# Modulation in six chunks inside the rope projections

## The chip, the cores and the metric

The kernel runs on one core of a Trainium2 chip. The metric is the device time of one execution in microseconds (us), as the median of several runs; lower is better.

## The reference

Two transformer layers over 2048 rows of 256 features (x, one batch). Each layer begins with a modulation: a vector c of 256 goes through silu and a product with a 256 x 1536 matrix, and the 1536 results are cut into six vectors of 256, namely shift, scale and gate for the attention half and for the feed-forward half.

```python
mod = (_silu(L0_c) @ L0_wmod).reshape(1, 6, 1, -1)
sa, ca, ga, sb, cb, gb = (mod[:, 0], mod[:, 1], mod[:, 2], mod[:, 3], mod[:, 4], mod[:, 5])
ga = (2 * (ga >= 0) - 1) * jnp.maximum(jnp.abs(ga), 0.25)
gb = (2 * (gb >= 0) - 1) * jnp.maximum(jnp.abs(gb), 0.25)
h = _layernorm(x) * (1 + ca) + sa
x = x + ga * _L0_attn_ref(h, wq, wk, wv, wo)
h = _layernorm(x) * (1 + cb) + sb
x = x + gb * _L0_ffn_ref(h, ...)
# the same again for layer 1, with its own c and wmod, a decay attention and a ternary ffn
```

The attention of layer 0 has 16 heads of 16; queries and keys are turned by a rope table before the causal softmax. All data are float32.

## The kernel before

The kernel is written engine by engine: each stage is a block with one program for each of TensorE, VectorE, ScalarE, GpSimd and SyncE, and semaphores order them. At the end of each stage `sem.clear()` (L65) clears its semaphores on GpSimd and passes a barrier of all engines. `Chain` (L75) orders VectorE's instructions among themselves: `did` counts an instruction, `link` also waits for it.

The stages in order: `modulation` (L175), `rope_front` (L447), `rope_attention` (L814), the routed feed-forward, the decay layer, the ternary feed-forward. The 2048 rows are 16 tiles of 128 rows, in four groups of four.

`modulation` loads both weight matrices (`wm`, 1.5 MB each), the unit matrix `ident` and all of x on SyncE's queue. VectorE spreads silu(c) over 128 columns (`scb`), so that TensorE's product gives each of the 1536 results on all 128 partitions (L223, three PSUM banks for a layer). VectorE picks the shift and scale results onto their partitions (a product with `ident` and a reduction, L244 and L252, into `mods`), takes the signs of the gate results (L248), ScalarE their magnitudes (L213), and VectorE joins them to `gates` (L257). It does all of both layers before the stage ends. Only layer 0's first scale and shift are read in `rope_front`.

`rope_front` begins with a block that normalizes the first group: statistics (L123, L126), root on ScalarE (L139), `xn` (L133), eight transposes on TensorE (L145), and scale and shift into `hT` (ScalarE L167 for one half, VectorE L171 for the other). Beside it GpSimd sets constant parts of `kst` (L503, two memsets) and `vg` (L504, L505) and casts two masks. Then four turns, a block and a clear each. In a turn TensorE projects each tile on queries and keys (L563, a pair of PSUM banks used in turn), each pair of tiles on values (L568), and transposes the turned tiles (L555); VectorE turns each tile by the rope table (L523, L525, L528), and between the tiles normalizes the next group; ScalarE copies the values out. From the second turn on ScalarE and VectorE also split the previous group's transposed parts in two (L279, L284), and SyncE stores them and loads them back in another layout. A fp32 matmul shows as two records in the trace.

The order in `rope_attention` is computed ahead by a planner and is fixed; it begins with matmuls of x on TensorE (L1106) that need no other engine.

Of the kernel before, what the change touches and what calls it, by code (L numbers as in the profile page):

```python
# [17 lines left out]
F32 = mybir.dt.float32  # L18
# [154 lines left out]


def modulation(nc, bank, x, ident, eps, mods, gates, ins):  # L175

    with ExitStack() as c:
        sb = lambda n, s: c.enter_context(nc.sbuf_tensor(f"mod_{n}", s, F32))  # L180
        cT = sb("cT", [P, 2, KD])
        scT = sb("scT", [P, 2, KD])
        scb = sb("scb", [P, 2, KD, P])
        ones = sb("ones", [P, P])
        wm = sb("wm", [P, 2, KD, 6 * D])
        own = sb("own", [P, 2, 2 * 2 * KD, P])
        mag = sb("mag", [P, 2, 2, D])
        sgn = sb("sgn", [P, 2, 2, D])
        sem = Stage(nc, c, "mod", "c", "wm0", "wm1", "ident", "x", "silu", "rep", "row", "signed", "abs", "vec")

        gate_at = ((1, 0), (2, D))
        own_at = ((0, 0, 4), (1, D, 2), (2, 0, 2))

        with nc.Block() as block:
            @block.sync
            def _(sp):
                for l in range(2):
                    sp.dma_start(cT[:, l, :], ins[f"c{l}"]).then_inc(sem["c"], 16)
                for l in range(2):
                    sp.dma_start(wm[:, l], ins[f"wmod{l}"]).then_inc(sem[f"wm{l}"], 16)  # L200
                    if l == 0:
                        sp.dma_start(ident[:], ins["ident"]).then_inc(sem["ident"], 16)
                sp.dma_start(x[:], ins["x"]).then_inc(sem["x"], 16)
                sp.wait_ge(sem["x"], 16)

            @block.scalar
            def _(a):
                a.wait_ge(sem["c"], 32)
                nc.scalar.activation(scT[:], cT[:], ACT.Silu).then_inc(sem["silu"], 1)
                for l in range(2):  # L210
                    a.wait_ge(sem["signed"], l + 1)
                    for n, (b, at) in enumerate(gate_at):
                        last = nc.scalar.activation(mag[:, l, n, :], bank[3 * l + b][:, at:at + D], ACT.Abs, scale=2.0)  # L213
                last.then_inc(sem["abs"], 1)

            @block.tensor
            def _(pe):
                pe.wait_ge(sem["rep"], 1)
                for l in range(2):
                    pe.wait_ge(sem[f"wm{l}"], 16)  # L220
                    for b in range(3):
                        for k in range(KD):
                            mm = nc.tensor.matmul(bank[3 * l + b][:], scb[:, l, k, :],  # L223
                                                  wm[:, l, k, b * 2 * D:(b + 1) * 2 * D],
                                                  start=(k == 0), stop=(k == KD - 1))
                        mm.then_inc(sem["row"], 1)

            @block.vector
            def _(v):
                chain = Chain(v, sem["vec"])  # L230
                nc.vector.memset(eps[:], LN_EPS)
                chain.link(nc.vector.memset(ones[:], 1.0))
                v.wait_ge(sem["silu"], 1)
                for l in range(2):
                    for k in range(KD):
                        last = nc.vector.tensor_scalar(scb[:, l, k, :], ones[:], scT[:, l, k:k + 1], None, ALU.mult)
                last.then_inc(sem["rep"], 1)
                v.wait_ge(sem["ident"], 16)
                for l in range(2):
                    done = 0  # L240
                    for b, at, blocks in own_at:
                        v.wait_ge(sem["row"], 3 * l + b + 1)
                        src = bank[3 * l + b][:, at:at + blocks * P].rearrange("p (n q) -> p n q", q=P)
                        chain.did(nc.vector.tensor_tensor(own[:, l, done:done + blocks, :], src,  # L244
                                                          ident[:].unsqueeze(1).to_broadcast([P, blocks, P]), ALU.mult))
                        done += blocks
                    for n, (b, at) in enumerate(gate_at):
                        last = nc.vector.tensor_scalar(sgn[:, l, n, :], bank[3 * l + b][:, at:at + D], 0.0, 0.5,  # L248
                                                       ALU.is_ge, ALU.subtract)
                    last.then_inc(sem["signed"], 1)  # L250
                    chain.settle()
                    chain.link(nc.vector.tensor_reduce(mods[:, l].rearrange("p a b k -> p (a b k)"), own[:, l], AX.X,  # L252
                                                       ALU.add))
                    nc.vector.tensor_scalar(mods[:, l, :, 1, :], mods[:, l, :, 1, :], 1.0, None, ALU.add)
# [2241 lines left out]
```

## Time and profile before

| | |
|---|---|
| median of 3 runs | 1470.86 us (1467.09 to 1483.21) |
| the profiled execution | 1479.27 us, of it 1477.5 us span |
| TensorE matmuls busy | 1390.7 us (94%) |
| VectorE busy | 944.0 us (64%) |
| ScalarE busy | 749.7 us (51%) |
| GpSimd busy | 429.8 us (29%) |
| DMA | 60.38 MB, mean 41 GB/s |

Busy time of an engine is the sum of its instructions over the whole span; what one stage waits for is seen in the timeline of that stage. PEclk is the granted TensorE clock as a share of full speed.

### The profile page before, as it was taken

The numbers are of one execution on the slowest core, as the hardware profiler recorded it, in microseconds if no ns is written. First come the engines' busy times: TensorE is split into PE (matmuls) and PEld (weight loads), VectorE is DVE, ScalarE is ACT, GpSimd is POOL, SyncE is SP. The second block draws the span as 40 slices with busy tenths as digits, with TensorE's granted clock in tenths as the row PEclk, the third lists the DMA queues.
The fourth block names the chain that finished last, engine by engine and source line by source line (L and its number), as shares of the span: only waits on it lengthen the run. The fifth ranks groups of instructions, "written<-read, shape, count | busy, mean of one in ns | idle before, by whom it ended". The sixth has DMA issues, their size and how long they took to land. (4 is left out here: it accounts for less than half of the span.)

```text
span 1477.5 us, 27022 instructions
## 1 busy us (share of the span) xinstructions
PE 1390.7 (94%) x10502; PEld 1044.9 (71%) x10502; DVE 944.0 (64%) x1569; ACT 749.7 (51%) x1449; POOL 429.8 (29%) x380
## 2 busy tenths in 40 slices
PE   3789999999999989789999999999999999999998
PEld 1455444444444545558899998999899898999887
DVE  5789888978888667653535354453665747546564
ACT  1123578868778852334544545354453534433564
POOL 3200001011100111203625436063551625434343
PEclk8899999989999999989999999999999999999999
DMA  4144100201100001020000101001120110202000
GB/s 179 57 162 141 50 2 25 64 2 44 46 1 2 3 23 39 0 93 1 8 33 16 51 15 51 4 19 44 30 65 16 37 44 30 61 1 86 29 29 30
DMA packets 32403, 60.38 MB, mean 41 GB/s; under 512 B 6291, under 2 KB 16788, under 8 KB 30228
## 3 DMA queue, kind: packets, MB, share of 16 engines
q1 hardware_dynamic: 32276, 58.64, 12.1%
q8 instruction: 85, 1.39, 0.4%
q14 instruction: 42, 0.34, 0.1%
HBM read 42.63 MB, written 15.73 MB: 39 GB/s over the span
## 5 line engine op out<-in xcount | busy, mean ns | idle before, releaser
L962 DVE TENSOR_REDUCE ra_pm<-psum 128x2 f32<-128x1024 f32 (+3 forms) x320 | 325.1, 1061 | 53.2 <-PE psum L1043 28.3
L1019 ACT ACTIVATE ra_prob<-psum 128x512 f32<-128x512 f32 (+3 forms) x640 | 298.5, 538 | 100.1 <-PE psum L1073 94.6
L1091 PE MATMUL psum<-ra_prob,vg 128*32 128x256 f32 (+2 forms) x2176 | 166.2, 394 | 0.5 <-POOL ra_prob L942 0.5
L96 PE MATMUL psum<-h1h,ahead_wh 128*128 128x512 f32 x384 | 160.7, 418 | 5.4 <-PEq L72 4.8
L1043 PE MATMUL psum<-kst,qst 48*128 48x512 f32 (+3 forms) x882 | 155.0, 407 | 4.2 <-DVE ra_pm L962 3.1
L98 PE MATMUL psum<-h1h,ahead_wl 128*128 128x512 f32 x384 | 151.4, 394 | 0.0
L97 PE MATMUL psum<-h1l,ahead_wh 128*128 128x512 f32 x384 | 150.4, 392 | 0.0
L1073 PE MATMUL psum<-qst,kst 50*128 50x512 f32 (+3 forms) x640 | 130.2, 426 | 4.1 <-ACT ra_prob L1019 1.7
L1043 PEld LDWEIGHTS psum<-kst,qst 48*128 48x128 f32 x882 | 77.1, 187 | 76.0 <-DVE ra_pm L962 34.2
L2108 DVE TENSOR_TENSOR x<-x,psum 128x512 f32<-128x512 f32 x56 | 38.3, 686 | 130.8 <-PE psum L98 130.7
L2008 POOL TENSOR_TENSOR da_ssum<-da_ssum,fe_upd 128x512 f32<-128x512 f32 x64 | 84.8, 1324 | 125.6 <-ACT fe_upd L1761 125.6
L2011 POOL TENSOR_TENSOR da_ogl<-fe_xn,da_ogh 128x512 fp32r<-128x512 f32 x64 | 84.9, 1327 | 115.9 <-ACT da_ogh L1773 115.8
L1746 ACT ACTIVATE v_all<-psum 128x512 f32<-128x512 f32 x128 | 76.1, 598 | 74.1 <-PE psum L98 74.1
L942 POOL TENSOR_SCALAR_AFFINE_SELECT ra_prob<-ra_prob 128x512 f32<-128x512 f32 x64 | 41.9, 656 | 233.6 <-ACT ra_prob L1019 233.4
L1746 ACT ACTIVATE ahead_h<-psum 128x512 f32<-128x512 f32 x64 | 38.2, 597 | 129.5 <-PE psum L98 129.5
L1073 PEld LDWEIGHTS psum<-qst,kst 50*128 50x128 f32 x640 | 59.4, 187 | 58.9 <-ACT ra_prob L1019 44.2
L1880 PE MATMUL psum<-ahead_xn,attn 128*128 128x128 f32 x512 | 96.7, 276 | 2.3 <-DVE ahead_xn L2081 2.3
L1091 PEld LDWEIGHTS psum<-ra_prob,vg 128*32 128x32 f32 x2176 | 47.9, 108 | 64.8 <-ACT ra_prob L1019 31.0
L2099 DVE TENSOR_TENSOR fe_xn<-fe_aT,ahead_h 128x512 f32<-128x512 f32 x64 | 57.2, 893 | 56.9 <-ACT fe_aT L1757 27.2
L1746 ACT ACTIVATE attn<-psum 128x512 f32<-128x512 f32 x64 | 38.5, 601 | 107.9 <-PE psum L98 107.9
L1883 PE MATMUL psum<-da_qd,da_state 128*128 128x128 f32 x480 | 92.8, 275 | 0.0
L2072 DVE SCALAR_TENSOR_TENSOR da_state<-da_state,ahead_kbdec,psum 128x128 f32<-128x128 f32 x240 | 83.1, 346 | 8.2 <-PE psum L1866 1.9
(247 smaller groups left out, 3104.5 us busy)
## 6 DMA issues: line engine op xcount, KB each, us to landing
qk_parts<-part SPq DMA_DIRECT2D x16, 512.0 KB, 4.8
ahead_raw<-in_wpair SPq DMA_DIRECT2D x8, 1024.0 KB, 5.6
kst<-qk_parts SPq DMA_DIRECT2D x96, 64.0 KB, 2.3
qst<-qk_parts SPq DMA_DIRECT2D x96, 64.0 KB, 2.3
mod_wm<-in_wmod SPq DMA_DIRECT2D x2, 1536.0 KB, 7.8
ternary<-da_tout SPq DMA_DIRECT2D x24, 128.0 KB, 1.9
fe_wo<-in_wo SPq DMA_DIRECT2D x9, 256.0 KB, 3.0
x<-in_x SPq DMA_DIRECT2D x1, 2048.0 KB, 13.7
```

Source lines behind the costliest of these rows:

```text
L96: nc.tensor.matmul(out, a[0], b[0], start=start, stop=False)
L97: nc.tensor.matmul(out, a[0], b[1], start=False, stop=False)
L98: return nc.tensor.matmul(out, a[1], b[0], start=False, stop=stop)
L962: nc.vector.tensor_reduce(pm[:, s % 2, t, 2 * pr:2 * pr + 2, p], bank.whole[:, banks[0]:banks[0] + 2, 0:w], AX.X, ALU.max).then_inc(sem["r ...
L1019: nc.scalar.activation(prob[:, b % NB, h, off:GN], bank[entry[-1][h % 2]][:, off:GN], ACT.Exp, scale=float(DK) ** -0.5).then_inc(sem["exp" ...
L1043: last = nc.tensor.matmul(out[hh][:, 0:w], qst[on, gi % 2, pr, cq * GN + t * P:cq * GN + (t + 1) * P], kst[on, gi % 2, pr, p * GN:p * GN + ...
L1073: nc.tensor.matmul(out[hh][:, off:GN], kst[on, gi % 2, pr, kb * P:(kb + 1) * P], qst[on, gi % 2, pr, cq * GN + off:(cq + 1) * GN], start=T ...
L1091: last = nc.tensor.matmul(AV[h * VW:(h + 1) * VW, on], vg[:, gi % 2, kb, h, :], prob[:, b % NB, h, on], start=(kb == 0), stop=(kb == GT * ...
L1746: nc.scalar.activation(dst, src, f, scale=scale).then_inc(sem["evac"], 1)
L1880: last = nc.tensor.matmul(out, v[:, b, h * D1:(h + 1) * D1], smask[:, n % 2, t, :], start=True, stop=(b == 0))
L1883: last = nc.tensor.matmul(out, state[:, b, :], qd[:, b * P:(b + 1) * P], start=False, stop=True)
L2011: nc.gpsimd.tensor_tensor(ogs[1][:, h, cols(j)], og[:, n % 2, :], ogs[0][:, h, cols(j)].bitcast(F32), ALU.subtract).then_inc(sem["ogl"], 1)
```

## The change

The separate stage `modulation` is gone. A class `Modulation` cuts the two weight matrices into six chunks of 512 columns (three for a layer; `CHUNKS`), each loaded into space that the attention uses later only (parts of `attn` and of `feed`). `rows` is TensorE's product for one chunk, `magnitude` ScalarE's and `take` VectorE's part of it. Chunk 0, which has the scale and shift that the first normalization needs, is done in the first block of `rope_front`; chunks 1, 2, 3 and 4 in the middle of turns 0 to 3 (`rows` between the second and the third tile's projection, in bank 2, which the fourth tile's projection then waits for), chunk 5 at the end of turn 3.

x is loaded by groups instead of at once, each with a semaphore of its own. SyncE issues the first group, `wqk`, `cos`, `sin`, `wv`, then the other groups and chunks 1 to 5, then the masks. ScalarE's queue issues c, chunk 0 and `ident`. GpSimd keeps `vg` in the first block; the two memsets of `kst` move into turns 0 and 1, the casts of the masks into turn 1. Two clears come in behind the last turn, for the semaphores of the modulation and of the loads; the clear of the old stage goes. In the diff, the removal of `modulation` and of the old loads (both printed above) and some lines around are left out.

```diff
+CHUNKS = [(0, 0), (0, 1), (0, 2), (1, 0), (1, 1), (1, 2)]
+CHUNKS_IN = ((1,), (2,), (3,), (4, 5))
+GATE_OF = {1: 1, 2: 2, 4: 3, 5: 4}
...
+class Modulation:
...
+        self.wm = [flat(attn[:, b * GT:(b + 1) * GT, :]) for b in range(3)]
+        self.wm += [feed.aT[:], flat(feed.upd[:]), flat(feed.xn[:])]
+        self.banks = [bank[2]] * 5 + [bank[0]]
...
+    def load(self, eng, ins, n):
+        l, b = CHUNKS[n]
+        eng.dma_start(self.wm[n], ins[f"wmod{l}"][:, :, b * 2 * D:(b + 1) * 2 * D]).then_inc(self.sem[f"wm{n}"], 16)
...
+    def rows(self, pe, n):
+        l = CHUNKS[n][0]
+        pe.wait_ge(self.sem["rep"], l + 1)
+        pe.wait_ge(self.sem[f"wm{n}"], 16)
+        for k in range(KD):
+            mm = self.nc.tensor.matmul(self.banks[n][:], self.scb[:, l, k, :], self.wm[n][:, k, :],
+                                       start=(k == 0), stop=(k == KD - 1))
+        mm.then_inc(self.sem["row"], 1)
...
+    def magnitude(self, a, n):
+        l, b = CHUNKS[n]
+        a.wait_ge(self.sem["signed"], GATE_OF[n])
+        if n > 1:
+            a.wait_ge(self.sem["read"], n)
+        self.nc.scalar.activation(self.mag[:], self.banks[n][:, (b - 1) * D:b * D], ACT.Abs, scale=2.0)\
+            .then_inc(self.sem["abs"], 1)
...
+    def take(self, v, chain, n):
+        nc, (l, b) = self.nc, CHUNKS[n]
+        v.wait_ge(self.sem["row"], n + 1)
+        if n:
+            v.wait_ge(self.sem["read"], n)
+        at, blocks = ((0, 4), (D, 2), (0, 2))[b]
+        src = self.banks[n][:, at:at + blocks * P].rearrange("p (n q) -> p n q", q=P)
+        chain.link(nc.vector.tensor_tensor(self.own[:, 0:blocks, :], src,
+                                           self.ident[:].unsqueeze(1).to_broadcast([P, blocks, P]), ALU.mult))
+        if b:
+            nc.vector.tensor_scalar(self.sgn[:], self.banks[n][:, (b - 1) * D:b * D], 0.0, 0.5, ALU.is_ge,
+                                    ALU.subtract).then_inc(self.sem["signed"], 1)
+        to = (self.mods[:, l, 0], self.mods[:, l, 1, 0, :], self.mods[:, l, 1, 1, :])[b]
+        if b == 0:
+            to = to.rearrange("p b k -> p (b k)")
+        chain.link(nc.vector.tensor_reduce(to, self.own[:, 0:blocks, :], AX.X, ALU.add))
+        if b != 1:
+            scale = self.mods[:, l, b // 2, 1, :]
+            last = nc.vector.tensor_scalar(scale, scale, 1.0, None, ALU.add)
+        if b:
+            v.wait_ge(self.sem["signed"], GATE_OF[n])
+            v.wait_ge(self.sem["abs"], GATE_OF[n])
+            last = nc.vector.scalar_tensor_tensor(self.gates[:, l, b - 1, :], self.mag[:], 0.5, self.sgn[:], ALU.max,
+                                                  ALU.mult)
+        last.then_inc(self.sem["read"], 1)
...
-                sp.wait_ge(sem["load"], 64)
+                def load_rows(g):
+                    sp.dma_start(rows(g), ins["x"][:, g * GT:(g + 1) * GT, :]).then_inc(loaded[f"x{g}"], 16)
+                load_rows(0)
+                sp.dma_start(wqk[:], ins["wqk"]).then_inc(loaded["wqk"], 16)
+                sp.dma_start(cos[:], ins["cos"]).then_inc(loaded["cos"], 16)
+                sp.dma_start(sin[:], ins["sin"]).then_inc(loaded["sin"], 16)
+                sp.dma_start(wv[:], ins["wv"]).then_inc(loaded["wv"], 16)
+                for g in range(1, GROUPS):
+                    load_rows(g)
+                    modulation.load(sp, ins, g)
+                modulation.load(sp, ins, 4)
+                modulation.load(sp, ins, 5)
+                sp.dma_start(mask_f[:], ins["mask"]).then_inc(loaded["mask"], 16)
+                sp.dma_start(idm_f[:], ins["halves"]).then_inc(loaded["mask"], 16)
...
+                chain = Chain(v, sem["vec"])
+                chain.did(nc.vector.memset(eps[:], LN_EPS))
+                chain.link(nc.vector.memset(modulation.ones[:], 1.0))
+                v.wait_ge(modulation.sem["silu"], 1)
+                modulation.repeat(0)
+                v.wait_ge(loaded["x0"], 16)
+                norm.vector(nc, v, chain, sem, rows(0))
+                modulation.repeat(1)
+                v.wait_ge(modulation.sem["ident"], 16)
+                modulation.take(v, chain, 0)
+                v.wait_ge(modulation.sem["read"], 1)
                 norm.modulate(nc, None, v, sem, hT, factor, shift)
...
+                for l in range(2):
+                    a.dma_start(modulation.cT[:, l, :], ins[f"c{l}"]).then_inc(modulation.sem[f"c{l}"], 16)
+                modulation.load(a, ins, 0)
+                a.dma_start(ident[:], ins["ident"]).then_inc(modulation.sem["ident"], 16)
+                for l in range(2):
+                    a.wait_ge(modulation.sem[f"c{l}"], 16)
+                nc.scalar.activation(modulation.scT[:], modulation.cT[:], ACT.Silu).then_inc(modulation.sem["silu"], 1)
                 norm.scalar_std(nc, a, sem)
+                a.wait_ge(modulation.sem["read"], 1)
                 norm.modulate(nc, a, None, sem, hT, factor, shift)
...
+                modulation.rows(pe, 0)
+                pe.wait_ge(modulation.sem["ident"], 16)
                 norm.tensor(nc, pe, sem)
...
                 chain = Chain(gp, sem["pool"])
-                for hh in range(2):
-                    chain.link(nc.gpsimd.memset(stacks.k[hh * 64 + 32:hh * 64 + 64].bitcast(F32), 1.0))
                 chain.link(nc.gpsimd.memset(stacks.vg[:], 0.0))
-                chain.link(nc.gpsimd.memset(stacks.vg[:, :, :, :, DK:DK + 1], 1.0))
-                gp.wait_ge(sem["mask"], 32)
-                chain.link(nc.gpsimd.tensor_copy(stacks.mask[:], mask_f[:]))
-                nc.gpsimd.tensor_copy(stacks.idm[:], idm_f[:])
+                nc.gpsimd.memset(stacks.vg[:, :, :, :, DK:DK + 1], 1.0)
...
+            chunk, end = CHUNKS_IN[g][0], CHUNKS_IN[g][1:]
+            QK = [bank[2], bank[3], bank[3], bank[2]]
...
+                        if t == 1:
+                            modulation.take(v, chain, chunk)
                         if t == 1 and not last:
+                            v.wait_ge(loaded[f"x{g + 1}"], 16)
                             norm.moments(nc, v, chain, sem, rows(g + 1))
                         if t == 2 and not last:
                             norm.normalize(nc, v, chain, sem, rows(g + 1))
...
+                                modulation.magnitude(a, chunk)
+                            if not last:
+                                norm.scalar_std(nc, a, sem)
                         a.wait_ge(sem["v"], i + 1)
...
+                        modulation.magnitude(a, n)
                     if not last:
...
                         for t in (2 * i, 2 * i + 1):
                             if i:
                                 turn_tile(t - 2)
+                            if t == 2:
+                                modulation.rows(pe, chunk)
+                                pe.wait_ge(sem["turned"], 2)
+                            if t == 3:
+                                pe.wait_ge(modulation.sem["read"], chunk + 1)
                             for k in range(KD):
...
                             for k in range(KD):
                                 mm = nc.tensor.matmul(bank[i][:, (t % 2) * D:(t % 2 + 1) * D],
...
+                        pe.wait_ge(sem["vcopy"], 1)
+                        modulation.rows(pe, n)
                     turn_tile(2)
...
+                        chain = Chain(gp, sem["pool"])
+                        chain.link(nc.gpsimd.memset(stacks.k[g * 64 + 32:g * 64 + 64].bitcast(F32), 1.0))
+                        if g == 1:
+                            gp.wait_ge(loaded["mask"], 32)
+                            chain.link(nc.gpsimd.tensor_copy(stacks.mask[:], mask_f[:]))
+                            nc.gpsimd.tensor_copy(stacks.idm[:], idm_f[:])
...
```

## Rows read from the trace of the kernel before

**Rows 1.** Timeline, modulation stage: start, length in us, engine, line, out<-in, count, [idle before].

```profile
1.71 0.43 SPq L200 DMA_DIRECT2D mod_wm<-in_wmod  x1
...
8.17 13.38 PE L223 MATMUL psum<-mod_wm,mod_scb 128*128 128x512 f32 x24 [8.17 <-DMA mod_wm<-in_wmod]
...
12.03 0.69 DVE L244 TENSOR_TENSOR mod_own<-psum,ident 128x512 f32<-128x512 f32 x1 [7.79 <-PE psum L223]
...
16.44 0.42 DVE L244 TENSOR_TENSOR mod_own<-psum,ident 128x256 f32<-128x256 f32 x1 [1.29 <-PE psum L223]
...
18.69 0.17 DVE L254 TENSOR_SCALAR mods<-mods 128x4 f32<-128x4 f32 x1
...
23.93 1.23 DVE L257 SCALAR_TENSOR_TENSOR gates<-mod_mag,mod_sgn 128x1024 f32<-128x1024 f32 x1
```

**Rows 2.** Windows, busy by engine, then PEclk, DMA share, GB/s.

```profile
5.00:10.00 5.00, 1.83 (x2) 0.84 (x3) 0.00 (x0) 0.00 (x0) 0.00 (x0) 1.00 1.00 416
```

**Rows 3.** The tile rf_xn, its writer: duration ns min/median/max, first and last start.

```profile
L133 DVE TENSOR_SCALAR rf_xn<-x,rf_mv,rf_rstd x16: 405/407/7091, 28.2 to 91.2; 128x256 f32<-128x256 f32 x16
```

**Rows 4.** Timeline from the first normalization to the start of turn 0.

```profile
25.77 13.93 POOL L503 MEMSET kst<- 32x8192 f32 x2 [25.26 <-POOLq L72]
...
25.81 1.40 DVE L123 BATCH_NORM_STATS2 rf_stats<-x 128x6 f32<-128x256 f32 x4 [0.66 <-PEq L72]
...
28.21 15.64 DVE L133 TENSOR_SCALAR rf_xn<-x,rf_mv,rf_rstd 128x256 f32<-128x256 f32 x4
39.76 3.55 POOL L504 MEMSET vg<- 128x4096 f32 x1
...
43.91 1.97 PE L145 MATMUL psum<-ident,rf_xn 128*128 128x128 f32 x8 [22.35 <-DVE rf_xn L133]
...
45.92 0.81 DVE L171 TENSOR_SCALAR rf_hT<-psum,mods 128x512 f32<-128x512 f32 x1 [2.06 <-PE psum L145]
...
47.44 5.66 PE L563 MATMUL psum<-rf_wqk,rf_hT 128*128 128x512 f32 x8 [1.56 <-PEq L72]
```

**Rows 5.** Groups by shape, 0 to 108 us: count, busy us, mean ns.

```profile
L248 DVE TENSOR_SCALAR mod_sgn<-psum 128x256 f32<-128x256 f32 x4 | 1.5, 414 | 0.0
```

**Rows 6.** Groups by shape, VectorE, 112 to 119 us.

```profile
L962 DVE TENSOR_REDUCE ra_pm<-psum 128x2 f32<-128x512 f32 x2 | 1.4, 694 | 0.2 <-PE psum L1053 0.2
L962 DVE TENSOR_REDUCE ra_pm<-psum 128x2 f32<-128x256 f32 x2 | 0.9, 426 | 1.0 <-PE psum L1053 1.0
```

**Rows 7.** Timeline, turn 0.

```profile
54.47 0.69 DVE L528 TENSOR_TENSOR rf_turned<-rf_straight,rf_crossed 128x512 f32<-128x512 f32 x1
...
55.10 1.88 PE L563 MATMUL psum<-rf_wqk,rf_hT 128*128 128x512 f32 x4
```

**Rows 8.** Timeline, turn 1.

```profile
64.19 3.67 PE L563 MATMUL psum<-rf_wqk,rf_hT 128*128 128x512 f32 x8 [1.01 <-PEq L72]
...
69.86 1.88 PE L563 MATMUL psum<-rf_wqk,rf_hT 128*128 128x512 f32 x4
...
70.42 0.69 DVE L528 TENSOR_TENSOR rf_turned<-rf_straight,rf_crossed 128x512 f32<-128x512 f32 x1
```

**Rows 9.** Timeline of TensorE, turn 3 and the start of the attention.

```profile
94.99 3.67 PE L563 MATMUL psum<-rf_wqk,rf_hT 128*128 128x512 f32 x8 [0.71 <-PEq L72]
...
108.14 3.67 PE L1106 MATMUL psum<-x,ident 128*128 128x512 f32 x8 [0.68 <-PEq L72]
```

**Rows 10.** Timeline across two clears in a row, behind the attention.

```profile
546.36 0.42 DVE L978 TENSOR_TENSOR attn<-psum,ra_rec 128x256 f32<-128x256 f32 x1
...
548.01 0.17 DVE L1393 MEMSET ff_ones<- 1x128 f32 x1 [1.23 <-PEq L72]
```

**Rows 11.** Windows, TensorE: length, busy, PEclk, DMA share, GB/s.

```profile
24.00:24.50 0.50, 0.00 (x0) 0.64 0.00 0
51.00:51.50 0.50, 0.50 (x2) 0.55 0.00 0
64.10:79.50 15.40, 13.60 (x56) 1.00 0.38 137
```

More of the change, by code:

```diff
@@ L172, in modulate @@
                                     ALU.mult, ALU.add).then_inc(sem["ln_hv"], 1)
[L175 to L254, printed above, removed]
-                v.wait_ge(sem["abs"], 1)
-                v.wait_ge(sem["signed"], 2)
-                nc.vector.scalar_tensor_tensor(gates[:], mag[:], 0.5, sgn[:], ALU.max, ALU.mult)
-        sem.clear()
@@ L450, in rope_front @@
+def rope_front(nc, bank, x, v_all, attn, stacks, feed, ident, eps, mods, gates, ins):
     with ExitStack() as c:
@@ L452, in rope_front @@
         norm = Norm(nc, c, "rf", ident, eps, bank[0:2])
+        modulation = Modulation(nc, c, bank, attn, feed, ident, mods, gates)
         hT = sb("hT", [P, KD, GN])
@@ L462, in rope_front @@
         mask_f = sb("mask_f", [P, 2, P])
-        sem = Stage(nc, c, "rf", *LN_SEMS, "load", "mask", "qk", "v", "turned", "vcopy", "pool")
+        sem = Stage(nc, c, "rf", *LN_SEMS, "qk", "v", "turned", "vcopy", "pool")
+        loaded = Stage(nc, c, "rl", *[f"x{g}" for g in range(GROUPS)], "wqk", "wv", "cos", "sin", "mask")
         heads = 2 * D // DK
@@ L518, in _ @@
                     chain = Chain(v, sem["vec"])
-                    if not first:
+                    if first:
+                        v.wait_ge(loaded["cos"], 16)
+                        v.wait_ge(loaded["sin"], 16)
+                    else:
                         stacks.low_parts(v, g - 1)
@@ L533, in _ @@
                             norm.normalize(nc, v, chain, sem, rows(g + 1))
+                    for n in end:
+                        modulation.take(v, chain, n)
                     if not last:
@@ L541, in _ @@
                     for i in range(GT // 2):
-                        if i == 1 and not last:
-                            norm.scalar_std(nc, a, sem)
+                        if i == 1:
+                            if CHUNKS[chunk][1]:
+                                modulation.magnitude(a, chunk)
+                            if not last:
+                                norm.scalar_std(nc, a, sem)
                         a.wait_ge(sem["v"], i + 1)
@@ L556, in turn_tile @@
                                                 turned[:, t, j * P:(j + 1) * P], ident[:])
+                    if first:
+                        pe.wait_ge(loaded["wqk"], 16)
                     for i in range(GT // 2):
@@ L591, in rope_front @@
         turn(GROUPS - 1, last=True)
+        modulation.sem.clear()
+        loaded.clear()
 NB = 4
@@ L2409, in build @@
         gates = sb("gates", [P, 2, 2, D])
-        modulation(nc, bank, x, ident, eps, mods, gates, ins)
         with ExitStack() as c0:
```

41 lines of the change are left out of this document (29 added, 12 removed).

## The prediction

> **What bounds the kernel now.** I read the page's two tables first (one core, TensorE near full use over the whole span), then the timeline of the first 110 us, because everything that the change touches lies there, and then the windows, the groups by shape and the waits that price it. The start is a serial stretch, not a busy one. The first projection of the rope front begins at 47.44 us [rows 4]. Ahead of it lie three pieces, one behind the other. The modulation: its first weight load is issued at 1.71, TensorE can start at 8.17, VectorE reads the first row at 12.03 and ends with the gates at 25.16 [rows 1]; the whole of x is being loaded beside it. Then a clear with a barrier. Then the first normalization, which should be short and is not: the statistics take their 1.40 us beside GpSimd's first memset, but the four L133 take 15.64 us, though a single one takes 0.41 at best in the row of its tile [rows 4, 3]. They end at 43.85, half a us after GpSimd's memset of `vg`; the two of `kst`, 13.93 together, had begun at 25.77. So the whole modulation and GpSimd's memsets stand ahead of everything else. After that the four turns run on VectorE nearly without a gap (in turn 1, from 64.19, `turned` of tile 1 is done at 71.11 and statistics follow at once), while TensorE has room.
>
> **Part 1: the front gets shorter.** Removed is the path to 47.44. In its place stands the longest of four chains in one block.
> The first weight chunk: it is a third of the first old load, 0.52 of 1.57 MB, issued third on ScalarE's queue, at about 1.7 as before, while SyncE issues x0 and `wqk` from about 0.8. No row shows a DMA issued by ScalarE or two queues at once. From both sides: at the 416 GB/s of 5 to 10 us [rows 2] the old load's bytes need 3.8 us of the 6.5 between its issue and TensorE's start, so 2.7 are fixed. Alone, the chunk's bytes need 1.3: 1.7 + 2.7 + 1.3 = 5.7. In the order of issue, x0, `wqk` and the chunk are together the 1.57 MB of the old load and start at 0.8: 7.3; with `cos` and `sin` ahead too, and an issue that costs ScalarE more, 8.5. I take 7.3, since its byte count is that of the row.
> The Trainium skill (DMA: Bandwidth & Descriptors, section "Queues, rings and completion order") says that each DMA engine goes round-robin between the queues that it has work for, a packet at a time; no run here shows it. By it the chunk would have half the rate and TensorE would start at an estimated 6.6, so the sum would gain 0.7.
> TensorE's four records of chunk 0 run at the lower clock as the old ones did, so VectorE gets the row 3.86 after their start [rows 1]: 11.2. `take(0)` is 0.69 (product, 512 wide) + 0.69 (reduction, 512 wide) + 0.17 (the add) and some 0.1 of handing over [rows 1, 6]: 12.8. Beside it TensorE transposes from about 10.8 for 1.97 [rows 4]: 12.8 as well. Modulate takes 0.81, and from its end to the next projection it is 0.71 [rows 4]: turn 0 begins at 14.4.
> The normalization is no longer late: x0, with the same bytes as the chunk and issued at 0.8, is there at 4.8, and its statistics (1.8), root and four L133 at 0.41 end near 9.5. `vg`'s memsets start near 0.8 and, the large one being 3.55 long [rows 4], are over by 5; they can hold only the replication of `scT`, which TensorE needs at 7.3.
> Saved: 47.4 - 14.4 = **33.0 us** (31.8 to 34.6 by the chunk's bounds).
> The clock: the granted clock fell to the 1.2 GHz level at 24.1, after TensorE had stood still since 21.55, and rose inside turn 0 only, near 51.4 [rows 11]; the eight records of the first two projections took 5.66 us there and 3.67 in turn 1 [rows 4, 8]. In the new front TensorE works for 5.4 us up to 1.6 us before turn 0. Whether it gets the 2.0 us back no row tells: I take half, **1.0** (0 to 2.0).
>
> **Part 2: the turns get longer.** One chunk goes into the middle of each turn, a second to the end of the last. It costs VectorE a wait for TensorE's row and the `take`, and VectorE is the chain there.
> A `take` with a gate is product 0.42, sign 0.41, reduction 0.43 (256 wide), product with the gate 0.43 (between a quarter of the old 1.23 and what the other 256-wide ones cost), with handing over 1.8; with the add as well 1.9; the chunk without a gate, 1.6 [rows 1, 5, 6]. ScalarE's magnitude lies beside the reduction.
> The wait: TensorE takes the chunk where it took the third projection. In turn 1 that was at 69.86, 5.67 after the turn's start; four records take 1.88, so the row is there at 7.55, while VectorE is free at 6.92 [rows 8]: 0.6 in turns 1 to 3. In turn 0 the same two numbers are 9.54 (55.10 + 1.88 - 47.44) and 7.72 (54.47 + 0.69 - 47.44) [rows 7]: 1.8.
> The fourth projection now waits for the `take`, but VectorE, with statistics and the third tile still to do, comes to it later than TensorE does: no cost, except in the last turn. There the chain is: `take(4)` ends 9.3 after the start, projection (1.9), values (1.7) and `rows(5)` (1.9) end at 14.8, `take(5)` at 16.7, and 0.7 later the next stage starts: 17.4, against 108.14 - 94.99 = 13.15 [rows 9]: 4.2.
> Sum: 3.6 + 2.5 + 2.2 + 4.2 = **12.5 us**. With nothing handed over for free (each of the five 0.7 dearer, as the tail of the old stage takes 2.4 us from its last product at 16.44 to 18.86 [rows 1]), it is 16.
> Moved at no cost: the loads of x1 to x3 and of the chunks (6.5 MB in all at 416 GB/s are over at 0.8 + 2.7 + 15.6 = 19, and chunk 1 is wanted at 22; if that cover went, a turn would wait for the rest of its load); GpSimd's `kst` memsets, now one of 7 us at the start of each of turns 0 and 1, where no L133 stands (it comes after the third tile's product, beyond 9.5 us), and its casts of the masks.
> Two more clears at the end: with two of them in a row at another place VectorE went from 546.78 to 548.01, 1.23 [rows 10], against 0.71 for one, so **1.0** for two.
> Sum: -33.0 - 1.0 + 12.5 + 1.0 = **-20.5 us**. The attention behind starts from the same state and should shift as a whole. The profiled execution took 1479.27, so it would be 1458.8; it stands 8.4 above the median of the three runs, 1470.86, from which the forecast is 1450.4.
>
> **Rivals.** **A, the memsets hold `turned` too.** The rows show that a running memset holds up a VectorE instruction that reads and writes SBUF alone, for a whole GpSimd instruction each, and not the statistics [rows 4]. L528 reads two SBUF tiles; none ran beside a memset. If it is held, turns 0 and 1, where tile 0's comes 3.4 to 5.1 and 4.3 us after the start (1.9 before tile 1's) [rows 7, 8], wait until 7.0; in turn 1 TensorE's chunk then ends at 10 instead of 7.55, some 2.4 us, in turn 0 0.3 to 2.4: together some 4, which leaves -16.5 and 1454. The Trainium skill is of two minds: its page GPSIMD Engine Reference, section "8. Key points", names instructions with two SBUF inputs among those that contend; its page SBUF — State Buffer, section "SBUF: two separate sides", does so only against a GpSimd instruction that reads SBUF, which a memset does not. The L133 rows agree with both.
> **B, the chunk waits behind all loads of SyncE.** Then the first chunk comes after all 6.5 MB, at 19 as worked out above, turn 0 begins near 26 and the gain is 9: 1462. For it: nothing shows how the queues share. Against: SyncE has issued only some three loads by then.
> **C, slower: the clock falls inside the turns.** TensorE waits for VectorE at new places. If its clock goes to 1.2 GHz there, a turn's 15 us of TensorE work (13.6 now [rows 11], with the chunk) become 30 against the 18 of VectorE's chain, 12 in each of four turns, 48 together: +27, 1498. It decides once the clock is low for more than two turns. Against: the granted clock is 1.00 throughout turn 1 [rows 11], whose gaps reach 1 us, and by the sums above the longest new gap in a turn is 1.1 us.
> **D, the takes are as dear as bounded above:** -17, 1454.
>
> **How the numbers follow.** The forecast has 0.62, A 0.11, B 0.10, C 0.05, D 0.12. Predicted is 1450. About 1% (14.7 us) is what a measurement of this kernel can tell from no change; its runs spread over 16 us. The forecast's own terms reach from -24 to -16.5 and the medians may be off by some 4, so 1442 to 1458; with A, D and most of B the range is 1441 to 1463. Faster by over 1% means below 1456.2: nearly all of the forecast, most of A and D: 0.70. Within 1%: B and the rest, 0.24. Slower by over 1%: C and what I have not seen, 0.06.
>
> **What would show it.** Turn 0's first projection near 14.4 us; four L133 of 0.41 in the front; VectorE's idle time ahead of the product with `ident` 1.8 in turn 0 and 0.6 later; turns of some 20, 18, 17.6 and 17.4 us; the attention's first matmul near 88 instead of 108.14. L528 of several us beside a memset would be A, a late chunk 0 B, a PEclk of 0.50 in a turn C. It would be wrong if the attention, though started 20 us earlier, ends no earlier: if it waits for something that does not move with the front, a load or the order of its steps.

## The result and the profile after

The changed kernel takes 1455.24 us, the median of 4 runs (1449.84 to 1457.61), beside 1474.55 for the kernel before, run alternately with it (4 runs, 1467.09 to 1483.21): a ratio of 0.988, with a 95% interval of 0.984 to 0.993. The profiled execution took 1457.61, with a span of 1455.8 and a mean granted clock of 0.982 (before: 1479.27, 1477.5 and 0.975). The runs of one kernel spread with their clock: of 18 later runs of the kernel before, the fastest had 1464.44 us at 0.982 and the slowest 1482.2 at 0.969, and a line through all gives 1.2 us for 0.001 of mean clock. One later run of the changed kernel took 1476.76 us at a clock of 0.966, counts as a slow one and is left out of its medians below.

Lines of the timeline of the changed kernel, up to the start of the attention:

```profile
0.80 3.51 POOL L526 MEMSET vg<- 128x4096 f32 x1 [0.29 <-POOLq L2544]
0.81 0.90 ACTq L507 DMA_DIRECT2D mod_cT<-in_c  x2
1.74 0.62 ACTq L388 DMA_DIRECT2D attn<-in_wmod  x1
7.12 1.28 ACT L512 ACT_TABLE_LOAD   x1 [7.12 <-DMA mod_cT<-in_c]
8.73 0.48 DVE L392 TENSOR_SCALAR mod_scb<-mod_ones,mod_scT 128x128 f32<-128x128 f32 x2 [7.63 <-ACT mod_scT L512]
9.12 1.40 DVE L123 BATCH_NORM_STATS2 rf_stats<-x 128x6 f32<-128x256 f32 x4
9.60 3.35 PE L401 MATMUL psum<-attn,mod_scb 128*128 128x512 f32 x4 [9.60 <-DMA attn<-in_wmod]
11.51 1.38 DVE L133 TENSOR_SCALAR rf_xn<-x,rf_mv,rf_rstd 128x256 f32<-128x256 f32 x4
13.20 0.68 DVE L421 TENSOR_TENSOR mod_own<-psum,ident 128x512 f32<-128x512 f32 x1
16.33 6.92 POOL L628 MEMSET kst<- 32x8192 f32 x1 [11.64 <-POOLq L72]
16.37 5.09 PE L602 MATMUL psum<-rf_wqk,rf_hT 128*128 128x512 f32 x8 [2.26 <-PEq L72]
21.21 0.69 DVE L550 TENSOR_TENSOR rf_turned<-rf_straight,rf_crossed 128x512 f32<-128x512 f32 x1
25.38 0.42 DVE L421 TENSOR_TENSOR mod_own<-psum,ident 128x256 f32<-128x256 f32 x1 [1.56 <-PE psum L401]
35.72 3.67 PE L602 MATMUL psum<-rf_wqk,rf_hT 128*128 128x512 f32 x8 [0.70 <-PEq L72]
43.31 0.42 DVE L421 TENSOR_TENSOR mod_own<-psum,ident 128x256 f32<-128x256 f32 x1 [0.67 <-PE psum L401]
53.63 3.67 PE L602 MATMUL psum<-rf_wqk,rf_hT 128*128 128x512 f32 x8 [0.72 <-PEq L72]
71.30 3.67 PE L602 MATMUL psum<-rf_wqk,rf_hT 128*128 128x512 f32 x8 [0.71 <-PEq L72]
86.27 0.43 DVE L421 TENSOR_TENSOR mod_own<-psum,ident 128x256 f32<-128x256 f32 x1 [1.43 <-PE psum L401]
89.53 5.37 PE L1162 MATMUL psum<-x,ident 128*128 128x512 f32 x8 [2.42 <-PEq L72]
```

Turn 0 begins at 16.37 instead of 47.44 [rows 4], and its four L133, here in the front, take 1.38 in all instead of 15.64. The turns, from start to start, take 19.35, 17.91, 17.67 and 18.23 (before, from [rows 4, 8, 9] and turn 2's start at 79.59: 16.75, 15.40, 15.40 and 13.15). So the attention begins at 89.53 instead of 108.14, 18.6 earlier: 31.1 from the front less 12.5 in the turns.

The same kernel's windows on TensorE (length, busy, PEclk, DMA share, GB/s), in front of turn 0, in it, and around the start of the attention:

```profile
15.50:16.00 0.50, 0.00 (x0) 0.82 1.04 389
19.00:19.50 0.50, 0.50 (x2) 0.77 1.05 373
89.50:91.00 1.50, 1.47 (x4) 0.97 0.21 61
91.00:92.00 1.00, 1.00 (x3) 0.50 0.48 121
```

PEclk fell before turn 0, where TensorE stood for 2.26 us, and came back near 19.2. Of the 2.0 us that the eight records of the first two projections lose to it [rows 4, 8], 0.57 are won (5.66 to 5.09). And it fell near 91, when TensorE was at work again behind the 2.42 us across the three clears: the eight records of the attention's first matmuls took 5.37 instead of 3.67 [rows 9].

Two rows of its DMA issues (KB each, median us from issue to landing), and below them the row of c before, where it stood alone at the head of SyncE's queue:

```profile
attn<-in_wmod ACTq DMA_DIRECT2D x1, 512.0 KB, 7.7
...
mod_cT<-in_c ACTq DMA_DIRECT2D x2, 1.0 KB, 5.2
```

```profile
mod_cT<-in_c SPq DMA_DIRECT2D x2, 1.0 KB, 1.8
```

### The profile page after: what moved, and what is told of

Its sections match the earlier page's. It is cut to its first block and busy times, and to the rows that moved or that the text cites. A ratio compares the mean times of both kernels' runs of the same rounds, so it can differ in the third digit from the quotient of the medians.

```text
span 1455.8 us, 27059 instructions
## 1 busy us (share of the span) xinstructions
PE 1387.8 (95%) x10502; PEld 1044.3 (72%) x10502; DVE 930.1 (64%) x1578; ACT 750.1 (52%) x1449; POOL 431.2 (30%) x380
## 5 line engine op out<-in xcount | busy, mean ns | idle before, releaser
L2116 DVE TENSOR_SCALAR da_ktok<-psum,ahead_kbdec 128x512 f32<-128x512 f32 x64 | 47.9, 748 | 65.2 <-PE psum L1900 65.2
```

## The experiments

The theory: the front got shorter because neither the whole modulation nor GpSimd's memsets stand ahead of turn 0 any more, and the turns got longer by the work of the chunks. The rivals are told with each run. All kernels but the two that say so compute the whole reference. Most of them ran once, with a profile, and are read by the starts of their stages; only three were timed several times.

**The memsets alone** (4 runs): the kernel before, with the two memsets of `kst` moved from the first block into turns 0 and 1.

```diff
-                for hh in range(2):
-                    chain.link(nc.gpsimd.memset(stacks.k[hh * 64 + 32:hh * 64 + 64].bitcast(F32), 1.0))
...
+                if g < 2:
+                    @block.gpsimd
+                    def _(gp):
+                        nc.gpsimd.memset(stacks.k[g * 64 + 32:g * 64 + 64].bitcast(F32), 1.0)
```

> The kernel before, with one part of the change alone: GpSimd's two memsets of kst move out of the front into turns 0 and 1. Theory (the memsets held L133, and cost nothing in the turns): the four L133 need about 2 us instead of 15.64, held only by what is left of the memset of vg; turn 0 starts near 34.5 instead of 47.44, the attention near 95 instead of 108.14; 13 us less, a ratio near 0.991. That would be over half of the change's gain without any chunk. Rival (the memsets only change place: in the turns VectorE is the chain, and they hold it there): L528 of turns 0 and 1 lasts up to 2.6 us, the attention starts at 98 or later. Second rival (the gain is the modulation's alone): the attention starts near 108, ratio 0.998 to 1.002.

Measured: 1456.79 us (1452.97 to 1460.17), ratio 0.988, interval 0.982 to 0.995. Its timeline:

```profile
25.13 3.51 POOL L502 MEMSET vg<- 128x4096 f32 x1 [24.62 <-POOLq L72]
...
27.57 2.27 DVE L133 TENSOR_SCALAR rf_xn<-x,rf_mv,rf_rstd 128x256 f32<-128x256 f32 x4
...
33.38 6.92 POOL L581 MEMSET kst<- 32x8192 f32 x1 [1.75 <-SPq L513]
33.42 5.22 PE L561 MATMUL psum<-rf_wqk,rf_hT 128*128 128x512 f32 x8 [1.56 <-PEq L72]
...
93.70 3.67 PE L1109 MATMUL psum<-x,ident 128*128 128x512 f32 x8 [0.68 <-PEq L72]
```

The attention starts 14.4 earlier than before, by this move alone (0.6 of it because the old modulation happened to end earlier here, 0.4 by the clock in turn 0); the turns keep their length (16.32, 15.41, 15.40, 13.15), and all 16 writes of `turned` take 0.69, memset or not. The six chunks, the loads ahead and the missing barrier add the other 4.2 (93.70 to 89.53), which the two times, 1456.79 and 1455.24, can't tell apart.

**The memsets back** (one run): the changed kernel with both memsets of `kst` first on GpSimd in the first block, ahead of `vg`.

```diff
+                for hh in range(2):
+                    chain.link(nc.gpsimd.memset(stacks.k[hh * 64 + 32:hh * 64 + 64].bitcast(F32), 1.0))
                 chain.link(nc.gpsimd.memset(stacks.vg[:], 0.0))
...
-                if g < 2:
+                if g == 1:
...
-                        chain.link(nc.gpsimd.memset(stacks.k[g * 64 + 32:g * 64 + 64].bitcast(F32), 1.0))
```

> The changed kernel, with the two memsets of kst put back into the first block. Theory (a running memset holds every VectorE instruction that reads and writes SBUF alone for the rest of that memset): the memsets run from 0.8 to about 18.6; the replication L392 waits for them first, so TensorE's chunk 0 starts near 18.6 instead of 9.60, and turn 0 near 25.5 instead of 16.37: 9 us more. Rival (the first block is bound by its loads, and the memsets hide behind them): turn 0 starts at 16.4 to 17.5.

Its timeline:

```profile
0.80 13.89 POOL L527 MEMSET kst<- 32x8192 f32 x2 [0.29 <-POOLq L2545]
...
8.47 6.38 DVE L392 TENSOR_SCALAR mod_scb<-mod_ones,mod_scT 128x128 f32<-128x128 f32 x2 [7.37 <-ACT mod_scT L512]
...
14.90 3.49 PE L401 MATMUL psum<-attn,mod_scb 128*128 128x512 f32 x4 [14.90 <-DVE mod_scb L392]
...
22.96 6.27 PE L604 MATMUL psum<-rf_wqk,rf_hT 128*128 128x512 f32 x8 [2.26 <-PEq L72]
...
97.31 3.67 PE L1163 MATMUL psum<-x,ident 128*128 128x512 f32 x8 [2.42 <-PEq L72]
```

Turn 0 begins at 22.96: 6.6 later than in the changed kernel, the theory's direction at some 0.7 of its size. The spreading of silu(c) (L392), 0.48 without a memset, took 6.38 and ended with the memsets; then L133, at most 1.30 for one, was held by `vg` only. The statistics (L123) were not held. The eight matmul records after 2.42 us of standing still took 3.67 here.

This run is also the change without the move of the memsets: its attention starts 7.8 later than in the changed kernel (6.6 up to turn 0, 1.2 by a longer turn 0, whose first records took 6.27 instead of 5.09) and 10.8 earlier than before. So the two parts of the change overlap: the move alone is worth 14.4, the rest alone 10.8, both together 18.6, and so 18.6 can't be split into a share for each.

**One clear instead of three** (one run): the last turn's clear takes the semaphores of the modulation and of the loads with it.

```diff
...
-            sem.clear()
+            if last:
+                sem.clear(modulation.sem, loaded)
+            else:
+                sem.clear()
...
-        modulation.sem.clear()
-        loaded.clear()
```

> The changed kernel, with the three clears behind turn 3 joined to one. Theory (two more barriers cost 1.0 to 1.4 us, and TensorE's 2.42 us of standing still ahead of the attention let its clock fall, which made its first eight matmuls 5.37 us long instead of 3.67): the attention starts at about 88.4 instead of 89.53, TensorE stands still for 1.3 us or less, its eight matmuls take 3.67, and the first score matmul comes at 92.0 instead of 94.83. Rival (the clock falls for what turn 3 does, not for the barriers): the eight matmuls stay at 5.4.

Its start of the attention:

```profile
87.71 3.67 PE L1163 MATMUL psum<-x,ident 128*128 128x512 f32 x8 [1.82 <-PEq L72]
```

TensorE stood for 1.82 instead of 2.42, turn 3 took 17.63 instead of 18.23, and the eight matmul records 3.67. So two clears less are worth 0.6, below what was expected; the 1.7 of the clock are taken up below.

**c first** (one run): SyncE issues both c ahead of x0, under one semaphore, and ScalarE's queue begins with chunk 0.

```diff
...
+                for l in range(2):
+                    sp.dma_start(modulation.cT[:, l, :], ins[f"c{l}"]).then_inc(modulation.sem["c"], 16)
                 load_rows(0)
...
-                for l in range(2):
-                    a.dma_start(modulation.cT[:, l, :], ins[f"c{l}"]).then_inc(modulation.sem[f"c{l}"], 16)
...
-                for l in range(2):
-                    a.wait_ge(modulation.sem[f"c{l}"], 16)
+                a.wait_ge(modulation.sem["c"], 32)
```

> The changed kernel, with c issued first on SyncE's queue and waited for with one semaphore, so that ScalarE's queue begins with chunk 0. Theory (in the new front the late arrival of c, at 7.1, and of chunk 0, at 9.4, sets turn 0's start, because both stand among the first loads of two queues): c is there near 3, chunk 0 near 7.5 to 8.5, TensorE starts at 7.5 to 8.5 instead of 9.60, and turn 0 at 14.3 to 15.3 instead of 16.37. Rival (the bytes ahead set chunk 0's arrival, whatever the order of the small ones): TensorE starts at 9.3 to 9.6, turn 0 at 16.1 or later. Second rival (the normalization's chain is as long): TensorE starts earlier, turn 0 does not.

Its timeline, and below it its DMA issues:

```profile
2.13 1.28 ACT L511 ACT_TABLE_LOAD   x1 [2.13 <-issue]
...
5.86 3.78 PE L401 MATMUL psum<-attn,mod_scb 128*128 128x512 f32 x4 [5.86 <-DVE mod_scb L392]
...
6.54 1.40 DVE L123 BATCH_NORM_STATS2 rf_stats<-x 128x6 f32<-128x256 f32 x4 [0.74 <-DMA x<-in_x]
...
14.04 5.58 PE L601 MATMUL psum<-rf_wqk,rf_hT 128*128 128x512 f32 x8 [1.63 <-PEq L72]
...
88.03 3.67 PE L1161 MATMUL psum<-x,ident 128*128 128x512 f32 x8 [2.75 <-PEq L72]
```

```profile
attn<-in_wmod ACTq DMA_DIRECT2D x1, 512.0 KB, 4.4
...
mod_cT<-in_c SPq DMA_DIRECT2D x2, 1.0 KB, 2.8
```

c lands in 2.8 instead of 5.2 us and the chunk behind no c in 4.4 instead of 7.7. TensorE starts 3.7 earlier, turn 0 only 2.3 earlier, because now x0, there at 6.54, and the normalization behind it are the longest chain: x0 now stands behind c, as the chunk did.

**Rows early** (one run): TensorE takes each turn's chunk ahead of the first values, in bank 1, where the row is there before VectorE comes; the two projection banks are used in turn again.

```diff
-        self.banks = [bank[2]] * 5 + [bank[0]]
+        self.banks = [bank[2]] + [bank[1]] * 4 + [bank[0]]
...
-            QK = [bank[2], bank[3], bank[3], bank[2]]
+            QK = [bank[2], bank[3], bank[2], bank[3]]
...
+                        if i == 0:
+                            modulation.rows(pe, chunk)
...
```

> The changed kernel, with TensorE's rows of a turn's chunk taken into bank 1 ahead of the first pair's values instead of into bank 2 ahead of the third projection, and chunk 5's ahead of the last values. Theory (VectorE, the chain of a turn, stands still for the row, 1.56 us in turn 0 and 0.67 in the others, while TensorE has room earlier): VectorE's wait ahead of the product with ident is gone, the turns last 17.8, 17.2, 17.0 and 16.8 us (now 19.35, 17.91, 17.67, 18.23; turn 0 by its clock up to 1.4 less in both), and the attention starts at 85.2 instead of 89.53. Rival (TensorE has no room: values, copies and transposes come later and the turn ends as late): turns 1 and 2 stay within 0.2 of what they are.

Measured: turns of 18.67, 17.16, 16.91 and 17.74, attention at 86.99:

```profile
86.99 5.37 PE L1161 MATMUL psum<-x,ident 128*128 128x512 f32 x8 [1.99 <-PEq L72]
```

VectorE waits for no row any more; in turn 0 it waits 1.00 for ScalarE's magnitude instead, which stands behind a copy of values. Some six tenths of the expected gain came (2.7 of 4.4 in the four turns); turn 3, bound by chunk 5 at its end, gave half a us.

**Copies instead of a memset** (one run): the changed kernel, with 12 GpSimd copies of 768 columns of x into a spare tile beside turn 2.

```diff
...
+                if g == 2:
+                    @block.gpsimd
+                    def _(gp):
+                        chain = Chain(gp, sem["pool"])
+                        for n in range(12):
+                            chain.link(nc.gpsimd.tensor_copy(spare[:], x[:, 0:3, :].rearrange("p t d -> p (t d)")))
```

> The changed kernel, with twelve GpSimd copies of 768 columns from x into a spare tile added to turn 2, some 0.8 us each, which read SBUF as the memsets do not. What the copies write is not used. Theory (a memset left L550, which reads two SBUF tiles, at 0.69 us because it does not read): beside the copies L550 waits for the running one, tiles 0 and 1 take 0.8 to 1.4 us in turn 2, while L545 and L547, with one input in PSUM, stay at 0.68. Rival (only VectorE instructions of the kind of L133 are held): L550 stays at 0.69 in turn 2 too.

Two lines of its timeline (the first two tiles of turn 2), then the writer of the spare tile (duration ns min/median/max, first and last start):

```profile
58.41 0.69 DVE L551 TENSOR_TENSOR rf_turned<-rf_straight,rf_crossed 128x512 f32<-128x512 f32 x1
...
60.33 0.88 DVE L551 TENSOR_TENSOR rf_turned<-rf_straight,rf_crossed 128x512 f32<-128x512 f32 x1
```

```profile
L640 POOL COPY rf_spare<-x x12: 827/827/1256, 54.1 to 64.6; 128x768 f32<-128x768 f32 x12
```

The second of the two tiles is held, by 0.19. Beside the first, which isn't, it is the copy begun after it that takes 1.256 instead of 0.827; a small write into `mods` takes 0.56 instead of 0.17. Turn 2 gets 0.46 longer. So rival A's mechanism exists, milder than expected, for a GpSimd instruction that reads SBUF, which a memset doesn't.

The attention starts 4.2 later here than in the changed kernel, and 3.3 of that is turn 3, beside which no copy runs:

```profile
72.23 6.56 PE L603 MATMUL psum<-rf_wqk,rf_hT 128*128 128x512 f32 x8 [0.67 <-PEq L72]
```

The clock fell near 71.2, ahead of that turn, though TensorE works and waits there as it does in the changed kernel (it had stood still for 0.94 and 0.77, there for 0.89 and 0.77).

**Without the chunks** (one run; what it leaves out is in the expectation), from which the turns' own cost was to be seen:

```diff
...
+                chain.did(nc.vector.memset(mods[:], 0.5))
+                chain.did(nc.vector.memset(gates[:], 0.5))
...
-                        if t == 1:
-                            modulation.take(v, chain, chunk)
...
-                                modulation.rows(pe, chunk)
                                 pe.wait_ge(sem["turned"], 2)
...
```

> The changed kernel without chunks 1 to 5: no rows, magnitudes or takes in the four turns; mods and gates are set to 0.5 by VectorE memsets at the start, and the loads and clears stay. Left out is thus the modulation from chunk 1 on. Theory (the chunk work lengthens the turns by its own time, as the prediction summed it): the turns fall to about 16.5 (15.4 at full clock), 15.4, 15.4 and 13.8 us (the last with the two more clears), and attention starts near 77.5 instead of 89.53. Rival (the turns are longer for something else that came with the change: the memsets of kst beside them, the loads of chunks, the clears): the turns stay above 17 us and attention starts near 87 to 89.

The turns take 17.11, 16.17, 16.16 and 15.29, the attention starts at 81.05: 8.5 of the 12.5 are gone, and neither expectation holds. Three lines of its timeline, in turns 2 and 3 and behind them:

```profile
56.58 1.98 PE L593 MATMUL psum<-rf_wqk,rf_hT 128*128 128x512 f32 x4 [1.14 <-DVE rf_turned L552]
...
74.76 0.69 DVE L547 TENSOR_TENSOR rf_straight<-psum,rf_cos 128x512 f32<-128x512 f32 x1 [2.08 <-PE psum L593]
...
81.05 3.67 PE L1150 MATMUL psum<-x,ident 128*128 128x512 f32 x8 [1.41 <-PEq L72]
```

The third tile's projection waits for the second turned tile, whose bank it takes in the new order, and with no chunk between them VectorE then waits for it. **The banks back** puts them in the old order in that same kernel, with the same work left out:

```diff
-            QK = [bank[2], bank[3], bank[3], bank[2]]
+            QK = [bank[2], bank[3], bank[2], bank[3]]
...
-                            if t == 2:
-                                pe.wait_ge(sem["turned"], 2)
```

> The run without chunks 1 to 5, with the projections' two banks used in turn again, as in the kernel before, so that the third tile's projection waits for the first turned tile and not for the second. Modulation from chunk 1 on is left out as there. Theory (what stayed of the longer turns there, 0.8 us in turns 1 and 2 and 2.1 in turn 3, is the new order of the banks, and in turn 3 two clears of 0.6): turns 1 and 2 take 15.4 us again, VectorE is not idle ahead of the third tile, turn 3 takes 14.3 to 14.4, and attention starts near 78. Rival (it is the memset or the loads beside the turns): turns 1 and 2 stay at 16.2, and attention starts near 81.

Measured: 15.20, 15.42, 15.39 and 13.93, attention at 76.65:

```profile
76.65 3.67 PE L1148 MATMUL psum<-x,ident 128*128 128x512 f32 x8 [1.45 <-PEq L72]
```

Turns 1 and 2 are as the theory had it; the attention is 1.4 earlier, mostly because turn 0 ran at the full clock here (3.67 for its first eight records). In turns 1 to 3, beside the chunks and the bank order that goes with them, only the two clears make a turn longer, by 0.78. Yet this execution took 1460.49 (mean clock 0.970) and the one with the attention 4.4 later 1440.87 (0.989). Its windows, inside the attention:

```profile
360.00:374.00 14.00, 13.59 (x158) 1.00 0.01 2
374.00:424.00 50.00, 49.99 (x280) 0.50 0.00 1
426.00:440.00 14.00, 13.41 (x154) 1.00 0.02 4
```

For 50 us the clock was at its 1.2 GHz level, with TensorE busy before and in them; the same two matmuls L1115 take 0.42 at 373.73 and 0.79 at 375.89. The changed kernel had 0.93 in those 50 us. Such stretches lie elsewhere in each execution, and by the line above 0.019 of mean clock is some 22 us: they, more than the front, make a single time early or late.

**The three together** (6 runs), one clear, c first and rows early, and **the changed kernel again** beside it on the same chip (5 runs):

> The changed kernel, with c issued first, with the rows early and with one clear at the end. Theory (the three add up): turn 0 starts at 14.0, the turns are as short as with the rows early, the last 0.6 shorter still; the attention starts at 82 instead of 89.53, 26 us before the kernel before: a ratio near 0.982, and 0.995 to the changed kernel. Rival (the parts share one cover, since in an earlier front the loads of the turns are late): the attention starts at 85 or later, ratio 0.986 or more.

> The changed kernel as it is, for the comparison with the three parts added up on the same chip. Both theories: a ratio near 0.988 to the kernel before. If TensorE's clock falls ahead of the attention for the length of the gap there, its first eight matmuls take 5.4 us again; if that is a matter of the execution, it may be 3.67 as well.

Measured: 1446.48 us (1442.28 to 1450.71), ratio 0.983, interval 0.979 to 0.986; the changed kernel 1453.98 (1450.8 to 1455.43), ratio 0.988, interval 0.984 to 0.992. The starts of turn 0 and of the attention in the three together, and of the attention in the changed kernel:

```profile
14.13 6.59 PE L596 MATMUL psum<-rf_wqk,rf_hT 128*128 128x512 f32 x8 [2.26 <-PEq L72]
...
85.29 3.67 PE L1161 MATMUL psum<-x,ident 128*128 128x512 f32 x8 [1.37 <-PEq L72]
```

```profile
89.98 3.67 PE L1162 MATMUL psum<-x,ident 128*128 128x512 f32 x8 [2.42 <-PEq L72]
```

The attention starts at 85.29 in the one and at 89.98 in the other, so 4.7 of the 7.5 between the medians are seen in the front; where the others come from isn't settled. That is the version to keep, though 82 was expected. The start is the rival's number, but not for the rival's reason, late loads: turn 0 began at 14.13 at the low clock (6.59 for the eight records of its first two projections, 5.28 with the rows early alone), which is 1.3, and most of the other 2.0 is what the rows early alone had fallen short of their expectation. The runs also show that the clock at the start of the attention is a matter of the execution: the changed kernel, with the same 2.42 us of standing still, took 3.67 for the eight matmul records here and 5.37 in the first profile. In the six runs where TensorE stood for 2.0 to 2.8 there, the clock fell in three and not in the other three.

## Why the prediction was right

Predicted was 1450.4 with 20.5 us gained. The kernel took 1455.24; 3.7 of the 4.8 between them is the kernel before, whose median was 1474.55 beside it and not 1470.86. The medians differ by 19.3, the profiled executions by 21.7, and the attention starts 18.6 earlier. The forecast's mechanism held in the main, and all of the 1.9 that the last number misses lies in the front. Its terms:

| term | predicted | measured |
|---|---|---|
| TensorE starts chunk 0 | 7.3 (5.7 to 8.5) | 9.60 |
| saved up to turn 0 | 33.0 (31.8 to 34.6) | 31.1 |
| clock in turn 0 | 1.0 | 0.57 |
| turns 0 to 2 longer, without the clock | 3.6, 2.5, 2.2 | 3.2, 2.5, 2.3 |
| turn 3 with two clears | 4.2 + 1.0 | 5.1 |
| start of the attention | -20.5 | -18.6 |

**Right.** The wait for a row is 1.56 in turn 0 and 0.67 in turns 1 to 3 (predicted 1.8 and 0.6), a `take` 1.5 to 1.8. In turn 3 chunk 5's row is there 14.97 after the start (predicted 14.8). That the memsets cost in the front, and nothing beside the turns, stands by two runs from both sides. What the prediction did not see is that the front's 33.0, which it booked as one path, is two parts that overlap: the move of the memsets gives 14.4 alone and 7.8 on top of the rest.

**The term that was mis-sized** is the start of turn 0, 2.0 late (16.37 instead of 14.4), and two chains made it late, within 0.3 us of each other. One is the first chunk: TensorE started on it 2.3 later than predicted, outside the bounds, and its row was done at 12.95. (Its four records took 3.35, the four of a later chunk 1.88; the prediction put that down to the lower clock, but PEclk is 1.00 there.) The other, the longer one, is VectorE's: it came to that row only at 13.20, and from 8.73 on it had been idle for 0.36 only, waiting for ScalarE's root. The prediction had the normalization end near 9.5, since x0 lands early, and so it did (near 5.2, an estimate from its issue at 0.81 and the shortest landing of the four loads of x, 4.4); but in VectorE's program L392 stands ahead of the statistics and waits for c, whose landing the prediction put at nothing. So L133 ended at 12.89.

Both chains hang on c. The working compared bytes, and c has hardly any; but it counts many packets: the profile's DMA queues have 704 packets on ScalarE's queue in the changed kernel and 416 in the run with c first, for the same 0.59 MB, so c's two loads are 288. In the changed kernel the two queues moved:

| us | ScalarE's queue: packets, MB | SyncE's queue: packets, MB |
|---|---|---|
| 2 to 5 | 164, 0.00 | 189, 0.71 |
| 5 to 6 | 115, 0.03 | 151, 0.34 |
| 6 to 8 | 255, 0.45 | 279, 0.33 |

Until near 6 ScalarE's queue moved little but c, about packet for packet with SyncE's large loads, and the chunk behind c came after that: 7.7 us from issue to landing, and 4.4 in the run with c first. The Trainium skill (DMA: Bandwidth & Descriptors, section "Queues, rings and completion order") has each engine alternate between queues by packets, and the trace agrees (164 beside 189). The prediction's estimate by it, 6.6, took half the rate for the chunk and left out c's packets ahead of it; by its own terms half the rate gives 6.9 (1.7 + 2.7 + 2.5). And behind c ScalarE's table for silu was loaded after c's two waits, at 7.12, and not ahead of the wait as in the run with c first (2.13, where one semaphore stands for both); why, no run separates. So silu(c) was spread at 9.2, the chunk there at 9.4.

**Rivals.** A fails: L550 takes 0.69 at 21.21, inside the memset that runs from 16.33 to 23.25, and in all 16 tiles. The Trainium skill (SBUF — State Buffer, section "SBUF: two separate sides") restricts the contention of two-input instructions to a GpSimd instruction that reads SBUF: 0.69 beside the memset and 0.88 beside a copy agree, and its page GPSIMD Engine Reference, section "8. Key points", is too wide here. B fails (9.60, not 19); the load that the chunk stood behind was c on its own queue, not all of SyncE's. C fails inside the turns 1 to 3, whose first projections take 3.67; that such a fall occurs is seen in the run with the copies (turn 3, 6.56). D fails: the takes are 1.8 at most. The prediction's general reading, that a memset holds a VectorE instruction that reads and writes SBUF alone, goes too far: it held L133 and L392, which read one tile and a column, and not L550.

**Where the sum stops.** "The attention should shift as a whole" is not what a single execution shows. 1.7 of the 18.6 were given back in its first eight matmul records in the profiled run, and the rest of the way from 18.6 to 21.7 is where the low stretches of the clock fell in the two executions. That the profiled sum came out within 1.2 us is partly chance, and so is it that the medians' difference did: the interval of the ratio is some 14 us wide. The start of the attention, 1.9 short of the forecast, is the better witness.

## What to carry to other kernels

Price each removed piece by itself, and on top of the others, also where they lie on one path: moving two GpSimd memsets away from VectorE instructions of the kind of L133, a few lines, brought 14.4 of the 18.6 us by itself, and the measured time of that kernel can't be told from the whole change's. In a start-up, look at what stands ahead in the same DMA queue, by packets and not by bytes only, and at what each engine's program puts first: here work whose data had landed stood behind an instruction that waited for c. Where the clock of a long stage behind the edit varies between executions, judge a few us at the front by when the next stage starts, and the total by many runs.

## What the hardware showed unexpectedly

The clock went to its 1.2 GHz level for 50 us in the middle of the attention while TensorE was busy 49.99 of them, in one execution and not in others of nearly the same program. A small load of c, 1 KB but 144 packets, took 1.8 us at the head of the only queue in use, 2.8 with another queue at work, and 5.2 on the second queue beside large loads. And a copy on GpSimd and a two-input addition on VectorE slow each other, now the one and now the other (0.827 to 1.256 and 0.69 to 0.88 us), while a memset of 6.92 us leaves the addition alone and holds L392, a tile times a column, to its own end.
